# A graph network's preparation block, its tables' stores, its short last chunks and its end, rearranged

**Profiler page.** One profiled execution on the slowest core, in us unless ns is written; L12 is line 12 of the kernel. 1 busy time (PEld: TensorE's weight loads), 2 busy tenths in 40 slices (PEclk: granted clock), 3 DMA queues, 4 the chain that ended last, 5 costly groups with the idle time before them and its releaser, 6 DMA issues. The chain is left out here.

```text
span 9093.8 us, 122166 instructions
## 1 busy us (share of the span) xinstructions
PE 5421.0 (60%) x23354; PEld 3960.0 (44%) x23355; DVE 5113.4 (56%) x11957; ACT 2556.5 (28%) x6195; POOL 5728.8 (63%) x4943
## 2 busy tenths in 40 slices
PE   0566666666666665388366666666636666666652
PEld 0344444444444444277244444444424444444431
DVE  5773333333333333322577777777747777777775
ACT  0012222222222222022133444443313434443431
POOL 1038888888888888300177777777527777777740
PEclk9556666666666666689677777777767777777776
DMA  2226666666666666800344444444434444444442
GB/s 75 89 26 69 70 69 70 69 70 69 70 69 70 69 69 70 150 12 0 95 135 130 134 134 130 134 135 130 92 106 130 134 130 135 134 130 134 134 110 59
DMA packets 520801, 872.86 MB, mean 96 GB/s; under 512 B 84636, under 2 KB 402650, under 8 KB 507384
## 3 DMA queue, kind: packets, MB, share of 16 engines
q0 software_dynamic: 421520, 677.37, 41.4%
q1 hardware_dynamic: 98952, 192.67, 6.0%
HBM read 597.90 MB, written 273.41 MB: 96 GB/s over the span
## 5 line engine op out<-in xcount | busy, mean ns | idle before, releaser
L1330 POOL DMA_INDIRECT gat_g_feat<-feat_table,gat_g_idx x3232 | 3074.1, 951 | 1824.5 <-issue 940.3
L551 POOL DMA_INDIRECT acc<-gcn_msg,gcn_idx x1616 | 2557.2, 1582 | 501.3 <-issue 403.6
L1585 PE MATMUL bank<-gat_g_feat,gat_g_hot 128*128 128x260 f32 x6464 | 2301.7, 516 | 933.6 <-DVE gat_g_feat L1486 654.9
L1585 PEld LDWEIGHTS bank<-gat_g_feat,gat_g_hot 128*128 128x128 f32 x6464 | 1553.0, 256 | 1424.1 <-issue 1071.6
L1506 DVE TENSOR_TENSOR acc<-bank,acc 128x260 f32 x3232 | 1376.0, 426 | 589.7 <-PE bank L1585 215.3
L644 PE MATMUL bank<-acc,gcn_spread 128*128 x3232 | 1397.3, 607 | 380.6 <-ACT gcn_spread L601 380.6
L1369 ACT ACTIVATE gat_g_dist<-row,rel 128x128 bf16<-128x128 f32 x3232 | 1030.6, 389 | 1660.9 <-PE bank L1585 1648.7
L644 PEld LDWEIGHTS bank<-acc,gcn_spread 128*128 128x128 f32 x3232 | 940.9, 305 | 659.3 <-issue 463.2
L590 DVE TENSOR_SCALAR gcn_idx<-gcn_pick,gcn_spare 128x4 int32<-128x4 f32 x404 | 92.8, 230 | 1817.6 <-POOLq L550 1800.7
L1486 DVE TENSOR_TENSOR gat_g_feat<-gat_g_feat,bank 128x1024 f32<-128x1024 f32 x808 | 978.4, 1211 | 2.6 <-ACT gat_g_feat L1354 2.6
L605 ACT COPY gcn_msg<-bank 128x512 f32<-128x512 f32 x808 | 434.4, 589 | 1809.9 <-POOLq L550 1738.6
(11 more groups left out here) (301 smaller groups left out, 5123.9 us busy)
## 6 DMA issues: line engine op xcount, KB each, us to landing
gat_g_rel_rows<-rel_table SPq DMA_DIRECT2D x102, 1024.0 KB
gat_g_feat<-feat_table,gat_g_idx POOLq DMA_INDIRECT x3232
acc<-gcn_msg,gcn_idx POOLq DMA_INDIRECT x1616, 3.8
acc<-zero SPq DMA_DIRECT2D x4, 6400.0 KB, 41.3
acc<-acc POOLq DMA_DIRECT2D x40, 640.0 KB, 9.7
feat_table<-acc SPq DMA_DIRECT2D x2, 6500.0 KB, 21.3
x_table<-acc SPq DMA_DIRECT2D x1, 6400.0 KB, 20.9
h_table<-h SPq DMA_DIRECT2D x1, 6400.0 KB, 38.0
```

The lines of the kernel that those rows point to most:

```text
L551: nc.gpsimd.indirect_dma_start(out=T.acc[k], in_=msg[:, s, k], in_offset=None, compute_op=ALU.add, out_offset=bass.IndirectOffsetOnAxis(ap ...
L1330: nc.gpsimd.indirect_dma_start(out=feat[:, q, k], out_offset=None, in_=T.feat, in_offset=bass.IndirectOffsetOnAxis(ap=idx[:, q, k:k + 1].b ...
L1585: nc.tensor.matmul(S.bank[k][:, 0:ROW], hot[:, g % 2, k * P:(k + 1) * P], feat[:, q, g * GROUP + k], start=True, stop=True).then_inc(sum_o ...
```

**Timings so far.**

| stretch of the span, us | what runs |
|---|---|
| 0 to 191 | preparation: dst loaded by 12.8, 49 counts until 115.3, window gathers until 157.6, `lines` signalled at 174.5 |
| 191 to 265 | load of x started (191.9), four clears issued from 206.5 |
| 265 to 333 | masks: VectorE's copies and compares of 51 chunks from 303.5, last pass at 330.6 |
| 4395 to 4468 | tables of attention layer 1: weights, projection; store issued at 4468.4 |
| 6634 to 6707 | tables of attention layer 2; stores issued at 6706.7 and 6707.8 |
| 6750 to 8839 | gathers of attention layer 2 (start not read exactly); last accumulation at 8838.4 |
| 8840 to 9094 | the end: division, residual and elu until 8906.7, x added by DMA, statistics from 8950.3, normalisation from 8969.5, weights and bias 8986.7 to 8996, projection until 9070, store |

**Reference program.**

```python
x = x + gcn(layernorm(x))        # relu(segment_sum(x[dst] * coef, src) @ W.T + b)
x = x + ffn(layernorm(x))        # top-2 of 8 experts, gelu, layernorm
h = gat_conv(layernorm(x), W1)   # 4 heads of 64, softmax over the edges of each dst
x = x + gat_conv(h, W2, residual=True)
x = x + layernorm(x) @ weight.T + bias
# gat_conv: e = leaky_relu(el[src] + er[dst]); a = softmax of e by dst
#           elu(segment_sum(feat[src] * a, dst) (+ h))
```

**Change tried.**

- Preparation: rather than 49 compare-and-count passes over all of dst, one small load of the first dst of each of 125 rows; a compare and a product with ones give for each bound the one row of 1600 edges that holds it; an indirect DMA fetches these rows, and one compare-and-count pass finishes. The load of x and the four clears are issued from ScalarE's queue within this block.
- Masks: the lines of windows come by DMA from the table in DRAM, and one compare replaces 51 copies and 51 compares.
- Chunks: the last 80 windows go as 32, 16, 16, 16 instead of 32, 32, 16.
- Attention tables: the projection reads normalised rows directly in layer 1, and its table is stored in five pieces while it runs. The store of h is issued ahead of layer 2's tables.
- End: division, residual, elu, the addition of x and the statistics run in one pipeline of ten pieces; the linear layer normalises as it feeds, GpSimd adds the bias, and the output is stored in pieces.
- `normalise` becomes two blocks, `moments` and the scaling.

```diff
+SHORT = CHUNK // 2
+LOOPS = 24
+SIZES = (CHUNK, SHORT, SHORT, SHORT)
+N_CH = 2 * LOOPS + len(SIZES)
...
+def size(c):
+    return CHUNK if not isinstance(c, int) or c < 2 * LOOPS else SIZES[c - 2 * LOOPS]
+def start(c):
+    if not isinstance(c, int) or c <= 2 * LOOPS:
+        return c * CHUNK
+    return 2 * LOOPS * CHUNK + sum(SIZES[:c - 2 * LOOPS])
...
-                sp.dma_start(dst_i[0:RAW_P, :], dst.rearrange("(p c) -> p c", p=RAW_P)).then_inc(dstd, 16)
+                sp.dma_start(first_i[0:RAW_P, :], dst.rearrange("(p c) -> p c", p=RAW_P)[:, 0:1],
+                             allow_slow_non_contiguous=True).then_inc(dstd, 16)
...
+                clear_tail(nc, nodes, tail_cleared)
+                pool.wait_ge(row_made, 1)
+                nc.gpsimd.indirect_dma_start(
+                    out=dst_i[:], out_offset=None, in_=dst.rearrange("(p c) -> p c", p=RAW_P),
+                    in_offset=bass.IndirectOffsetOnAxis(ap=row_i[:].bitcast(U32), axis=0)).then_inc(row_in, 16)
...
-                dve.wait_ge(made, 5)
-                V.memset(cnt[:], 0.0).then_inc(cnts, 1)
-                st.then(V.tensor_scalar(dst_i[0:RAW_P, :], dst_i[0:RAW_P, :], 7, None, ALU.arith_shift_right))
-                st.then(V.tensor_copy(dst_b[0:RAW_P, :], dst_i[0:RAW_P, :]))
-
-                step = 7
-                with dve.Fori(0, NBLK // step) as i:
...
-                        V.tensor_scalar(junk[0:RAW_P, :], dst_b[0:RAW_P, :], thr[0:RAW_P, bass.ds(b, 1)], 0.0,
-                                        ALU.is_lt, ALU.add, accum_out=cnt[0:RAW_P, bass.ds(b, 1)]).then_inc(cnts, 1)
-                dve.wait_ge(cnts, NB)
+                st.then(V.tensor_copy(first[0:RAW_P, :], first_i[0:RAW_P, :]))
+                V.tensor_scalar(below[0:RAW_P, :], bounds[0:RAW_P, :], first[0:RAW_P, 0:1], None,
+                                ALU.is_gt).then_inc(compared, 1)
+                dve.wait_ge(row_out, 1)
+                st.then(V.tensor_scalar(row[:], S.bank[1][:, 0:1], -1.0, 0.0, ALU.add, ALU.max))
+                V.tensor_copy(row_i[:], row[:]).then_inc(row_made, 1)
+                dve.wait_ge(row_in, 16)
+                st.then(V.tensor_scalar(dst_i[:], dst_i[:], 7, None, ALU.arith_shift_right))
+                st.then(V.tensor_copy(dst_b[:], dst_i[:]))
+                st.then(V.tensor_scalar(junk[:], dst_b[:], S.col[:, 0:1], 0.0, ALU.is_lt, ALU.add,
+                                        accum_out=part[:]))
+                st.mark(V.tensor_scalar(spread[:, 0], S.ident[:, 0:NB], row[:, 0:1], None, ALU.mult))
+                st.mark(V.tensor_scalar(spread[:, 1], S.ident[:, 0:NB], part[:, 0:1], None, ALU.mult))
                 V.memset(off[:], 0.0).then_inc(counted, 1)
+                st.wait()
                 dve.wait_ge(counted, 1)
+                dve.sem_inc(counted, 1)
                 dve.wait_ge(summed, 1)
...
+            @block.scalar
+            def _(act):
+                load_nodes(act, x, nodes, tail_cleared, h_in)
+                act.wait_ge(zeroed, 1)
+                act.wait_ge(lines, 1)
+                for k in range(GROUP):
+                    act.dma_start(in_dram(T.acc[k])[:, 0:NB],
+                                  bc(zero[:, None, :], [P, NB, D])).then_inc(acc_cleared, 16)
...
-                pe.wait_ge(counted, 1)
-                nc.tensor.matmul(S.bank[0][:, 0:NB], S.ones[:], cnt[:], start=True, stop=True).then_inc(summed, 1)
+                pe.wait_ge(compared, 1)
+                nc.tensor.matmul(S.bank[1][:, 0:1], below[:], S.ones[:, 0:1], start=True,
+                                 stop=True).then_inc(row_out, 1)
+                pe.wait_ge(counted, 2)
+                nc.tensor.matmul(S.bank[0][:, 0:2 * NB], S.ones[:], spread[:].rearrange("p k b -> p (k b)"),
+                                 start=True, stop=True).then_inc(summed, 1)
...
+def normal_block(V, x, b, mean, rstd, to):
+    return V.tensor_scalar(to, x[:, bass.ds(b * D, D)], mean[:, bass.ds(b, 1)], rstd[:, bass.ds(b, 1)],
+                           ALU.subtract, ALU.mult)
...
-                                   ).then_inc(widened, 1)
+                for h in range(HEADS):
+                    to = lines[h * CHUNK:(h + 1) * CHUNK]
+                    sp.dma_start(to[:, 0:FULL], T.rel[0:FULL * CHUNK * P].rearrange(
+                        "(c j e) -> j c e", j=CHUNK, e=P)).then_inc(lines_in, 16)
+                    for c in range(FULL, N_CH):
+                        sp.dma_start(to[:, c], T.rel[start(c) * P:(start(c) + CHUNK) * P].rearrange(
+                            "(j e) -> j e", e=P)).then_inc(lines_in, 16)
...
-                for c in range(N_CH):
-                    dve.wait_ge(turned, c + 1)
-                    if c >= 2:
-                        dve.wait_ge(compared, c - 1)
-                    V.tensor_copy(line[:, c % 2], S.bank[c % 4][:, 0:P]).then_inc(taken, 1)
-                    dve.wait_ge(taken, c + 1)
-                    V.tensor_tensor(M.keep[:, c * KEEP + 1:c * KEEP + P], line[:, c % 2, 1:], line[:, c % 2, 0:P - 1],
-                                    ALU.is_equal).then_inc(compared, 1)
-                dve.wait_ge(compared, N_CH)
+                    st.mark(V.tensor_scalar(to[:, 0:FULL, at:at + CHUNK], in_chunks(of), -1.0, BIG, ALU.add, ALU.mult))
+                    st.mark(V.tensor_scalar(to[:, FULL:, at:at + SHORT], in_shorts(of), -1.0, BIG, ALU.add, ALU.mult))
+                dve.wait_ge(lines_in, 16 * HEADS * (1 + N_CH - FULL))
+                st.wait()
+                V.tensor_tensor(M.keep[:].rearrange("p (c x) -> p c x", x=KEEP)[:, :, 1:P], lines[:, :, 1:],
+                                lines[:, :, 0:P - 1], ALU.is_equal).then_inc(compared, 1)
...
+        def stores(block, done):
+            @block.sync
+            def _(sp):
+                for b in range(0, NB, PIECE):
+                    sp.wait_ge(done, RING + b + PIECE)
+                    sp.dma_start(in_dram(T.feat)[:, b:b + PIECE], view[:, b:b + PIECE, 0:ROW]).then_inc(feat_kept, 16)
+        project(nc, S, f"gat_p{layer}", weight, WROW, normal, post, lambda sb, sem: None, stores=stores)
...
+        def steps(g, quads):
+            return range(g, QUADS) if g == quads - 1 else (g,)
...
+                def used(c):
+                    return c * CHUNK if not isinstance(c, int) else start(c - 2) + 2 * CHUNK
                 def gather(c, q, i, quads, more):
                     pool.wait_ge(idx_made, c + 1)
                     for g in range(quads):
-                        pool.wait_ge(sum_out, c * CHUNK + (g + 1) * GROUP)
...
-                            if g == 3:
-                                scores(c + 1, 1 - q, i + q, not (isinstance(c, int) and c + 2 == N_CH))
-                            elif g == 4:
-                                in_window(c + 1)
-                            elif g == 5:
-                                across(c + 1)
-                            elif g == 6:
-                                whole_max(c + 1)
-                            elif g == 7:
-                                weigh(c + 1, 1 - q, 0)
+                            for step in steps(g, quads):
+                                if step == 3:
+                                    scores(c + 1, 1 - q, i + q, size(c + 1) == CHUNK)
...
+def gat_end(nc, S, T, A, acc, h, mean, rstd, weight, bias):
...
+            @block.sync
+            def _(sp):
+                for c in range(pieces):
+                    at = slice(c * step, (c + 1) * step)
+                    if c >= 2:
+                        sp.wait_ge(summed, c - 1)
+                    sp.dma_start(per_block(rest[:, c % 2]), in_dram(T.h)[:, at]).then_inc(rest_in[c % 2], 16)
+                    if c == 1:
+                        for n in range(2):
+                            half = slice(n * (NB // 2), (n + 1) * (NB // 2))
+                            sp.dma_start(in_sbuf(h)[:, half], in_dram(T.x)[:, half]).then_inc(x_in, 16)
+                        sp.dma_start(rows[:], A["L1_ffn_weight"].rearrange("(o p) i -> p o i", p=P)).then_inc(loaded, 16)
+                        sp.dma_start(bias[:], bc(A["L1_ffn_bias"].rearrange("(a d) -> a d", a=1), [P, D])
+                                     ).then_inc(loaded, 16)
+                sp.wait_ge(loaded, 32)
...
+                    V.tensor_tensor(sums[:, q].rearrange("p (n d) -> p n d", d=HD),
+                                    by_head[:, c * n:(c + 1) * n, 0:HD],
+                                    bc(inv[:, c * n:(c + 1) * n].unsqueeze(2), [P, n, HD]),
+                                    ALU.mult).then_inc(divided, 1)
+                    dve.wait_ge(divided, c + 1)
+                    dve.wait_ge(rest_in[q], 16 * (c // 2 + 1))
+                    V.tensor_tensor(sums[:, q], sums[:, q], rest[:, q], ALU.add).then_inc(summed, 1)
+                result(0)
+                for c in range(pieces):
+                    q = c % 2
+                    if c + 1 < pieces:
```

(169 more changed lines are left out.)

269 lines of the change are left out of this document (141 added, 128 removed).

**After the run.** New time over old: 0.9694, so faster.

The changed kernel takes 8816.63 us (median of 4 runs, 8815.45 to 8823.26), the kernel before 9099.46 us (4 runs, 9088.01 to 9102.4). The ratio is 0.9694, 95% interval 0.9682 to 0.9706: 283 us less. The changed kernel was not run again beside the experiments; the kernel before was, and took 9096.2 us there, so differences between medians of the two sessions are good to a few us.

What follows compares the result with a forecast made beforehand. The prediction took the changed stretches as bound by waits at stage ends, not by the busiest engine. Its terms, 88 + 35 + 15 + 49 + 16 + 65 - 20 - 3, gave 245 us less, so 8855 us, range 8805 to 8905 us.

Steps and rivals of the forecast that it cites:

- the gathers themselves did not slow: Attention layers: strongest way to end slower was 3232 gathers of 951 ns slowing by 0.09 us, costing 290 us, giving 9145 us.
- Bounds from the one row that holds each: Preparation: 49 VectorE counts of about 2.05 us each replaced by about 15 us of work, 88 us less.
- Clears issued inside the preparation: Ahead of the masks: 74.0 us idle goes, but the clears hold the block's end about 40 us, 35 us less.
- Masks from DMA: Masks: 51 copies and compares become one pass, less any wait for the lines, 15 us less.
- Tables of layer 1: Ahead of layer 1's gathers: table store hidden behind the projection, 16 us less; a normalisation pass goes, 16 us less.
- a term of 16 us: Ahead of layer 1's gathers: 21.3 us wait for the table hides behind the projection, the split stands alone, 16 us less.
- The normalisation pass: Layer 1: a pass like the 16.2 us one of the end goes, 16 us less.
- Tables of layer 2: Ahead of layer 2's gathers: the 38.0 us wait for h hides behind the projection, 33 us less.
- The end: End, 255 us: idle, passes and most of the store go, against 25 us for x and ten 8.5 us pieces; 65 us less.
- Three short chunks at the end of each layer: Attention layers' last chunks: score steps run one after another with nothing to hide them, 10 us more per layer, 20 in all.
- Two blocks for one normalisation: Normalisation split into two blocks: 3 us more.

**Why the prediction held, and where its steps did not.**

The measured 8816.6 us lies in the forecast range of 8805 to 8905 us, 38 us below the forecast 8855 us. The gain comes from waits and repeated passes between the long gather stages, as was forecast, and the gathers themselves did not slow (952 ns after, 951 ns before). The main cause of the outcome is the shorter way through the preparation and the masks to the next stage, the degrees: it starts at 175.1 us in place of 333.5 us, 158.4 us of the 272.5 us between the traces. Its largest part is the block bounds. With the 49 counting passes put back alone the kernel took 8918.2 us, 101.5 us more, and in the trace the bounds come 95.8 us later. The second cause is the end, 70.5 us shorter.

Step by step:

- **Bounds from the one row that holds each: forecast 88 us, measured 93.3 us.** Right. The bounds were known at 23.1 us rather than 116.4 us, with 9.9 us of waiting for the fetched rows in it; without the load of x beside them the wait was 6.4 us. The forecast's own figures, 49 passes at 2.05 us less 15 us, give 85.5 us rather than 88 us.
- **Clears issued inside the preparation: forecast 35 us, measured 33.4 us.** Right, with its mechanism: the issue of 54 us holds the end of the block, and VectorE's idle time goes from 74.0 to 40.8 us, not to nothing. With the load of x and the clears back in blocks of their own the kernel took 8858.2 us, 41.6 us more; the idle time was 74.4 us again, and 9.6 us of waiting for a row behind the clears came back with it.
- **Masks from DMA: forecast 15 us, measured 31.7 us.** The step was mis-sized. The one compare took 3.65 us in place of 26.8 us and waited for no line. With the clears back in a block of their own the masks still took 22.1 us less than before. The other 9.6 us are the wait for the last row of positions, which stands behind the clears in the same queue there, as it did before; the forecast left it out although the trace of the kernel before had that wait, with 8.7 us.
- **Tables of layer 1: forecast 32 us, measured 26.7 us.** The store is hidden as forecast: from the start of the projection's last copy to the first gather 24.7 us before, 8.2 us after, for a term of 16 us. The normalisation pass was mis-sized: 16 us forecast, 10 us measured. What ran ahead of the projection got 17.1 us shorter, but the projection, which now normalises each block as it feeds it, got 6.9 us longer, and the forecast left that out.
- **Tables of layer 2: forecast 33 us, measured 19.1 us.** The term missed what an earlier store does to what is issued behind it. The wait for the stores fell, and by more than forecast: from the start of the projection's last copy to the first gather 45.5 us before, 7.7 us after. But the weights of this layer stood behind the 6.4 MB of h in the queue, and VectorE waited 24.2 us for them rather than 6.1 us. With the store of h issued behind the weights the wait was 6.8 us and the kernel took 8803.7 us. The Trainium skill ("DMA: Bandwidth & Descriptors", "Queues, rings and completion order") has each engine of the DMA take the descriptors of a queue's ring in order. The trace agrees: h landed at 6468.7 us, and the first instruction on the weights started at 6470.9 us.
- **The end: forecast 65 us, measured 70.5 us.** Right. x was waited for 16.3 us rather than 25 us, and a piece took 8.4 us (forecast 8.5 us). The new end put alone into the kernel before shortened the end to 183.8 us, as in the changed kernel.
- **Three short chunks at the end of each layer: forecast 20 us of loss, measured 7 us.** This term was mis-sized, and its mechanism was incomplete. The forecast counted the score steps that now run with nothing beside them, and left out both the shorter tail and the wait for a buffer. Layer 2 ends 43.5 us behind the start of its last gather rather than 62.4 us, but GpSimd is idle 22 us longer between the gathers, since a short chunk occupies a whole buffer. Without the gathers' own time the two layers took 1112.6 to 1113.3 us with short chunks, in four profiles, and 1105.6 to 1106.5 us with long ones, in four. The times cannot tell so little: with the last 80 windows as 32, 32, 16 again the kernel took 8821.1 us, against 8816.6 us.
- **Two blocks for one normalisation: forecast 3 us of loss, not shown.** The two stages that hold them are 1.0 and 2.1 us longer than before, but the second is also 2.1 us longer in the kernel before with only the new end, where its code is unchanged, and the stretch that holds the first varies by up to 3 us between profiles in which its code is the same.
- **Not forecast: 12.0 us in the indirect adds**, 1616 of them at a median of 1540 ns rather than 1550 ns. The kernel before with only the new end shows the same (1540 ns), the kernel before with its accumulator moved by 1200 bytes does not (1551 ns). The cause is open.
- **The layers are 11 us longer in all** (7.1 and 3.9 us). The short chunks account for 7 us of it. Most of the rest is the gathers' own time, 3077.6 us against 3074.1 us, and that varies without a change of their code: it was 3086.4 us in the kernel before with 1200 bytes held and nothing else changed.

The forecast, 245 us by its terms, came near the 272.5 us of the traces with misses on both sides: 16.7 us too little for the masks, 12 us unforeseen, some 9 us too much loss for the layers, 14 us too much gain for layer 2's tables, and 5 us either way for the bounds, the end and layer 1's tables. That these misses leave only 27.5 us in the sum is in part luck.

**What to carry to other kernels.**

A block of the program ends only when its last transfer has been issued: in every profile here the masks began 2 to 3 us behind the end of the clears' issue. So a large transfer issued near the end of a block holds it, and another queue does not help: four clears of 6.4 MB took 54 to 56 us to issue from either. One issued early in a block of long computation holds nothing, but is not free: x, loaded at the start of the preparation, made rows fetched beside it arrive some 3 us later. When a store is moved earlier, look at what is issued behind it, and put the small loads that an engine waits for ahead of it. A smaller last piece shortens the tail, but that need not shorten the stage: with two buffers, a piece of half the size still takes a whole one, and here the longer wait for a buffer cost more than the tail gave back. And where a difference of a few us is looked for in stages of thousands of equal instructions, take their own time out first: 3 ns more for each of 3232 gathers is 10 us.

**What the runs showed of the hardware.**

- The issue of four transfers of 6.4 MB took 54.1 us from ScalarE's queue, 56.1 us from SyncE's, and they landed 18 to 22 us behind one another. In the changed kernel the first was issued in 0.4 us, and what came next in the queue was held until some 5 us before the transfer ahead of it landed. The second clear's issue ended at 97.5 us and the first clear landed at 102.6 us, and so on for the others (116.4 and 121.5, 135.2 and 140.7). The small load of weights behind the store of h did the same: its issue took 14.5 us and ended at 6462.8 us, and h landed at 6468.7 us. The Trainium skill ("DMA: Bandwidth & Descriptors", "Issuing engines are not separate DMA queues") says that issuing is usually small relative to the transfer; for transfers this large, one behind another, the trace differs.
- VectorE's normalisation of a block, 128x256 f32 in SBUF, took 418 ns on average in the separate pass of the kernel before. In the linear layer of the changed kernel GpSimd adds the bias to another block in 0.72 us beside it. There 24 of the 50 normalisations start during such an add; they take 585 ns on average and end 147 to 153 ns behind the add. The others take 412 ns. The Trainium skill ("SBUF — State Buffer", "SBUF: two separate sides") has GpSimd and VectorE in a two-port mode lock one pair of ports against each other, the first one for its whole instruction; those ends agree with that. It cost nothing here: ahead of the transposes that read these blocks TensorE had no idle time.
- An instruction's time can change with a part of the program that runs some 5000 us later: the median of the indirect adds went from 1550 to 1540 ns with the new end alone. By what way is not shown.
